# Neighbouring query rows exchanged by DMA between partitions instead of projected a second time

**Profile.** The page is one execution under the profiler, slowest core; times in us unless marked ns, Lnnn a source line. Parts: engine busy times, 40 slices in busy tenths (PEclk is TensorE's granted clock), DMA queues, the critical chain, the costliest instruction groups (busy, mean ns, idle before and its releaser), DMA issues. The chain is left out here.

```text
span 504.8 us, 7901 instructions
## 1 busy us (share of the span) xinstructions
PE 455.7 (90%) x2808; PEld 287.6 (57%) x2808; DVE 367.5 (73%) x670; ACT 271.0 (54%) x520; POOL 202.8 (40%) x234
## 2 busy tenths in 40 slices
PE   4739999899999999999998999999999879988896
PEld 1313347558766876687775455556665446454553
DVE  3799876998799899764787687777647773566624
ACT  3998965448466465242206576767564414333263
POOL 3436934999669936515344380111120011201010
PEclk9879968999999999999999999999999999999999
DMA  9837631554255215768676145550008600291011
GB/s 253 203 115 234 184 106 43 140 176 134 65 144 190 93 61 185 232 199 145 138 144 144 47 112 97 97 97 3 3 23 146 84 3 4 64 163 25 3 45 42
DMA packets 64610, 55.36 MB, mean 110 GB/s; under 512 B 5952, under 2 KB 53296, under 8 KB 64560
## 3 DMA queue, kind: packets, MB, share of 16 engines
q1 hardware_dynamic: 63708, 54.84, 43.9%
q10 hardware_dynamic: 864, 0.03, 0.1%
HBM read 45.48 MB, written 9.08 MB: 108 GB/s over the span
## 5 line engine op out<-in xcount | busy, mean ns | idle before, releaser
L1735 DVE TENSOR_REDUCE mx<-psum 128x2 f32<-128x512 f32 (+1 forms) x192 | 116.3, 642 | 40.8 <-PE psum L712 21.6
L1398 ACT ACTIVATE area<-psum 128x1024 f32<-128x1024 f32 x96 | 90.5, 952 | 66.7 <-PE psum L975 40.2
L1465 POOL TENSOR_TENSOR area<-area 128x1024 f32<-128x1024 f32 x31 | 74.1, 2394 | 41.4 <-DVE psum L1650 26.7
L670 PE MATMUL psum<-xnT,area 128*128 128x256 f32 x352 | 83.6, 386 | 1.0 <-DVE area L1784 1.0
L670 PEld LDWEIGHTS psum<-xnT,area 128*128 128x128 f32 x352 | 66.7, 193 | 17.5 <-issue 7.7
L1650 DVE TENSOR_TENSOR_SCAN psum<-psum,area 128x1024 f32<-128x1024 f32 x32 | 73.3, 2289 | 2.3 <-ACT psum L1168 1.5
L581 PE MATMUL psum<-heads_w,ident 128*128 128x512 f32 x128 | 63.2, 618 | 5.1 <-DVE heads_w L1655 5.1
L1533 POOL TENSOR_SCALAR mr<-mx 128x32 f32<-128x32 f32 x12 | 2.9, 243 | 148.4 <-issue 89.3
L1168 ACT ACTIVATE psum<-area,negA 128x255 f32<-128x255 f32 x128 | 52.9, 461 | 0.0
L712 PE MATMUL psum<-area 72*128 72x256 bf16 x256 | 47.1, 273 | 4.8 <-DVE mx L1735 2.5
L690 PE MATMUL psum<-area 128*128 128x256 f32 x176 | 42.4, 380 | 0.5 <-DVE area L1786 0.5
(11 more groups left out here) (240 smaller groups left out, 707.0 us busy)
## 6 DMA issues: line engine op xcount, KB each, us to landing
area<-bcd SPq DMA_DIRECT2D x64, 256.0 KB, 3.6
kd<-parts SPq DMA_DIRECT2D x18, 256.0 KB, 3.7
area<-kd SPq DMA_DIRECT2D x8, 576.0 KB
area<-qd SPq DMA_DIRECT2D x24, 192.0 KB
area<-q2d SPq DMA_DIRECT2D x8, 384.0 KB
area<-twd SPq DMA_DIRECT2D x14, 128.0 KB, 3.4
qd<-parts SPq DMA_DIRECT2D x12, 128.0 KB, 3.0
q2d<-parts SPq DMA_DIRECT2D x12, 128.0 KB
```

Of the source, the lines that this page charges most:

```text
L670: m = pe.matmul(psum[:, 6 + g % 2, L * n:L * n + L], gate_up_w[:, 4 * f + 2 * n + k, :], xnT[:, k, L * q:L * q + L], start=(k == 0), stop= ...
L1398: act.activation(Pb[2 * (g % 2) + kt][:, 0:2 * wide].rearrange("p (a b) -> p a b", a=2), psum[:, 2 + 2 * kt:4 + 2 * kt, 0:wide], ACT.Exp, ...
L1465: pool.tensor_tensor(dBu[i % 2], w[i // PAIRS].unsqueeze(1).to_broadcast([P, 2, 2, L]), Bs[i % BCR].unsqueeze(2).to_broadcast([P, 2, 2, L] ...
L1735: v.tensor_reduce(mx[:, u % 2, qt, h:h + 2], psum[:, jj, 0:2 * w].rearrange("p (j k) -> p j k", j=2), AX.X, ALU.max).then_inc(S("max"), 1)
```

**Starting point.**

| what | value |
|---|---|
| median of 3 runs | 509.2 us (507.45 to 509.84) |
| profiled execution | 506.74 us, span 504.8 us |
| PE busy | 455.7 us (90%) |
| DVE busy | 367.5 us (73%) |
| ACT busy | 271.0 us (54%) |
| POOL busy | 202.8 us (40%) |
| DMA, whole span | 55.36 MB, mean 110 GB/s |
| mean granted PE clock | 0.975 |

**Reference program.**

```python
def apply_axial_rope(x, pos):
    b, n, h, d = x.shape
    ...
    xr = x.reshape(b, n, h, p, half, 2)
    x1, x2 = (xr[..., 0], xr[..., 1])
    out = jnp.stack([x1 * cos - x2 * sin, x1 * sin + x2 * cos], axis=-1)
    return out.reshape(b, n, h, d)
...
q = (x @ Wq).reshape(b, n, N_HEADS, HEAD_DIM)
...
q = apply_axial_rope(q, pos_map)
k = apply_axial_rope(k, ctx_pos_map)
```

**Modification.** Four of the eight query projections and their copies from PSUM are gone, and with them the load of `wq2` (`wq2` stays as a buffer for routing weights). In their place `swap_rows` copies the odd rows of `qr` onto the even rows of `tmpq_of` and the other way round, from SBUF to SBUF, two transfers of 64 partitions x 2 KB for each half and group. The rotation waits for the exchange. `store_tw(3)` moves ahead of `load_q(1)`.

```diff
-                    load(wq2[:, :, :], "wq2", "ld_late")
...
+            def swap_rows(half, k):
+
+                sp.wait_ge(S("q_out"), 2 * half + k + 1)
+                for n in range(2):
+                    sp.dma_start(tmpq_of[half][n:P:2, k, :], qr[1 - n:P:2, k, 512 * half:512 * half + 512])\
+                      .then_inc(S(f"q_swapped{k}"), 16)
+
             store_k(1)
+            swap_rows(0, 0)
             store_k(2)
             sp.wait_ge(S("k_stored"), 288)
...
             load_q(0)
             sp.wait_ge(S("y_gated"), 4)
             first_k(1)
+            swap_rows(0, 1)
+            store_tw(3)
             load_q(1)
-            store_tw(3)
             store_q(0, 1)
...
             load(wout, "wout", "ld_heads")
+            for k in range(2):
+                swap_rows(1, k)
             for u in range(LAG, UNITS):
...
-            def q_half(half, n, k, at):
+            def q_half(half, k, at):
 
                 for kk in range(2):
-                    m = pe.matmul(bank(at), (wq1, wq2)[n][:, kk, P * k:P * k + P],
+                    m = pe.matmul(bank(at), wq1[:, kk, P * k:P * k + P],
                                   xnT[:, kk, 512 * half:512 * half + 512], start=(kk == 0), stop=(kk == 1))
                 m.then_inc(S("q_proj"), 1)
...
-                        q_half(0, 0, 0, 4)
+                        q_half(0, 0, 4)
...
-                else:
-                    pe.wait_ge(S("q_out"), 1)
-                    q_half(0, 1, 0, 4)
...
-                if f < 2:
-                    q_half(0, f, 1, 2 + f)
+                if f == 0:
+                    q_half(0, 1, 2)
...
-                if 0 <= job < 6:
+                if 0 <= job < 4:
...
-                        q_half(1, job % 2, (job - 2) // 2, 7)
+                        q_half(1, job - 2, 7)
...
             if n == 0:
                 eng.wait_ge(S("k_stored"), 288)
-                eng.wait_ge(S("q_out"), 4 * half + 2 * k + 2)
+                eng.wait_ge(S("q_out"), 2 * half + k + 1)
+                eng.wait_ge(S(f"q_swapped{k}"), 32 * (half + 1))
                 step(eng.tensor_tensor(q, q, cosT[:, hs], ALU.mult))
...
-                dst = tmpq_of[half][:, k, :] if n else qr[:, k, 512 * half:512 * half + 512]
-                act.activation(dst, bank(at), ACT.Copy).then_inc(S("q_out"), 1)
+                act.activation(qr[:, k, 512 * half:512 * half + 512], bank(at), ACT.Copy).then_inc(S("q_out"), 1)
```

More of the change, by code:

```diff
@@ L732, in early_maxima @@
                 if n == 0:
-                    pe.wait_ge(S("q_out"), 4)
+                    pe.wait_ge(S("q_out"), 2)
                 maxima(n)
@@ L750, in _ @@
                         pe.wait_ge(S("n2_out"), 2)
-                        pe.wait_ge(S("ld_late"), 16 * 9)
-                        q_half(0, 0, 0, 4)
+                        pe.wait_ge(S("ld_late"), 16 * 8)
+                        q_half(0, 0, 4)
                     if f < 2:
@@ L826, in turn_maxima @@
                 elif s == LAG + 1:
-                    pe.wait_ge(S("q_out"), 8)
+                    pe.wait_ge(S("q_out"), 4)
                 else:
@@ L927, in side @@
                     if job > 2:
-                        pe.wait_ge(S("q_out"), 4 + job - 2)
+                        pe.wait_ge(S("q_out"), job)
                     if job < 2:
@@ L1064, in turned_out, with q_out @@
                 act.activation(xnT[:, k, 512 * half:512 * half + 512], bank(at), ACT.Copy).then_inc(S("n2_out"), 1)
-            def q_out(half, n, k, at):
-                act.wait_ge(S("q_proj"), 4 * half + 2 * k + n + 1)
-                if half == n == k == 0:
+            def q_out(half, k, at):
+                act.wait_ge(S("q_proj"), 2 * half + k + 1)
+                if half == k == 0:
                     act.wait_ge(S("k_parts"), 6)
-                dst = tmpq_of[half][:, k, :] if n else qr[:, k, 512 * half:512 * half + 512]
-                act.activation(dst, bank(at), ACT.Copy).then_inc(S("q_out"), 1)
+                act.activation(qr[:, k, 512 * half:512 * half + 512], bank(at), ACT.Copy).then_inc(S("q_out"), 1)
             def m_out(u, at):
@@ L1312, in _ @@
                     if q == 2 and f == 10:
-                        q_out(0, 0, 0, 4)
+                        q_out(0, 0, 4)
                 if q < 2:
@@ L1320, in _ @@
                     key_cast(3)
-                if q == 2:
-                    q_out(0, 1, 0, 4)
                 act.preload_act_table_set(LN_EXP)
@@ L1337, in _ @@
                     second_weight(3)
-                if f < 2:
-                    q_out(0, f, 1, 2 + f)
+                if f == 0:
+                    q_out(0, 1, 2)
             act.preload_act_table_set(LN_EXP)
@@ L1383, in side @@
                     turned_out(1, job, 7)
-                if 2 <= job < 6:
-                    q_out(1, job % 2, (job - 2) // 2, 7)
+                if 2 <= job < 4:
+                    q_out(1, job - 2, 7)
             for s in STEPS:
```

**Predicted.** The prediction took TensorE to bound the kernel where the change acts. It summed 509.2 + 3 (first half) - 1.5 (second half) to some 510.5 us, leaned lower for possibly emptier weight-load queues to 510.0 us, range 505.3 to 513.3 us.

**Effect.** Slower: a run takes 2.0% more time than it did.

The changed kernel takes 517.16 us (median of 3, 516.1 to 518.25) against 509.2 us: the ratio is 1.0198, 95% interval 1.0138 to 1.0259 (the two medians alone give 1.016, which lies inside that interval). It is slower by 8 us, and its time lies 3.9 us above the range of the prediction. The profiled executions are 517.16 and 506.74 us long (spans 515.4 and 504.8 us), so the two traces differ by 10.6 us, more than the medians do; the profiled execution of before is shorter than all three timed ones.

A forecast was written before the change was run, and what follows sets the result against it.

The forecast's parts named there:

- 3 us lost in the first half: First half: exchange behind 1.15 MB of loads until about 236 us; GpSimd's rotation and the stage's end some 3 us later.
- 1.5 us gained in the second half: Second half: one removed projection lies ahead of VectorE's rotation; 1.7 us less up to 0.3 us for the exchange.
- The prediction's starting point: From 210 to 256 us: TensorE bounds the kernel, busy 22.0 of 22 us and 23.5 of 24 us.
- The strongest way to the other side: Exchange not held up, landing within 3 us of issue; both halves keep 1.5 to 2 us, time 505.7 us.

**Why the prediction was wrong.**

**The main cause.** Taking four query projections away from TensorE (6.9 us of work) made the kernel 8 us slower, because the exchange that feeds GpSimd's first-half rotation landed behind two loads of 576 KB each. GpSimd's rotation started at 237.94 instead of 232.44 us, its weighted expert blocks came 5.3 us later, and TensorE waited 4.88 us for the first. The stretch from the first query projection to the end of the experts grew from 60.67 to 66.82 us. With the exchange in the first half alone that stretch was 66.15 us and the kernel 1.05% above the one before (interval 0.38 to 1.72%); with it in the second half alone the kernel was 0.37% above (-0.1 to 0.85%). With one load ahead of the exchange instead of two, the stretch was 62.25 us. Set against the prediction's terms, in the traces: 3 us lost in the first half came out as 6.15 us, 1.5 us gained in the second half as nothing, and TensorE's idle time, which had no term, as 2.8 us; another 2.45 us have no known cause.

**The first half: mechanism right, size off.** The prediction said that the exchange waits behind the two loads, that GpSimd's chain starts 3 us later, and that the projections saved on TensorE turn into waiting. The order of events is in the trace, but the start was 5.5 us later (6.4 us, counted from the first query projection) and the stretch 6.15 us longer. The term took 1.15 MB at 146 GB/s from 228 us on, so 236 us, and left the exchange's own time behind the loads out: it landed at 237.9 us. The exchange took 2.0 us with nothing ahead of it, 4.3 us behind one load and 7.3 us behind both. The prediction's starting point, that TensorE bounds the kernel here because it is busy 23.5 of 24 us, holds only in part: in both kernels VectorE updated the residual behind the experts 8.13 us after GpSimd's last weighting, so taking work from TensorE could gain next to nothing unless GpSimd came earlier.

**The second half: the step that failed.** The prediction said that one of the two projections removed there lay ahead of VectorE's rotation and would bring it forward, for a gain of 1.5 us. (With the 3 us lost in the first half the terms add up to 510.7 us, where it says some 510.5.) The order of the program says otherwise: of the four places, the first two lie ahead of the rotation and the last two beside it, and the change keeps the first two filled, the second one with a projection that had stood third. The rotation starts 7.27 us after the first projection in both kernels, and TensorE waits 3.65 us behind it instead of 0.32 us. The gain was zero: with the exchange in the second half alone the rotation still came 18.38 us after the residual behind the experts, against 18.39 us before.

**The term that was missing: the clock.** The prediction's sum gave TensorE's new idle time no cost. Behind the 3.65 us wait the granted clock stood at 0.50 from 300 to 304 us, and the stretch from that rotation to VectorE's next reciprocal grew from 10.99 to 13.75 us. With two idle projections in the place of the removed ones the clock stayed at 1.00 and the stretch was 10.83 us. So a saving beside a longer VectorE chain came out as a loss of 2.8 us in the trace. By the median of the whole kernel those idle projections gave 2.3 us back, with overlapping intervals. Behind the 4.88 us wait for GpSimd the clock fell too, but there it cost next to nothing: with that wait filled by idle projections the clock stayed up, and the stretch only went from 66.82 to 66.12 us, since GpSimd sets its end.

**What stays open.** A further 2.45 us lies between the experts and the second rotation, where the clock stood at 0.50 from 276 to 280 us (20.84 instead of 18.39 us). The stage is longer in the traces of all eight kernels with the exchange in the first half (19.33 to 22.50 us), and not in the kernel before nor in the one with the second half alone (18.39 and 18.38 us). Filling the wait of 4.88 us didn't remove it, and neither did idle projections at all four places (22.50 us). What brings it was not found. Nor is it shown that the kernel before never has it: one execution of it was traced, shorter than its median, and of two of its longer ones (509.2 and 511.0 us) the mean clock was 0.966 and 0.965 against 0.975 in that trace. The exchange between the loads and all four places filled still left the kernel 0.66% above the one before (0.35 to 0.98%).

**The strongest way to the other side.** The prediction's other case was an exchange that isn't held up and a gain of 3.5 us. Issued ahead of both loads, the exchange did land within 2.1 us and GpSimd started 28.17 us after the first query projection, no earlier than before (27.68 us), so the 1.5 to 2 us that this case counted on in the first half weren't there. And TensorE then waited 3.36 us for the query load, and the kernel took 515.24 us. Both transfers are wanted at about the same time by different engines. With the exchange between the two loads TensorE did not wait for the query load, and the kernel took 513.27 us, still 1.31% above the one before (0.66 to 1.96%).

**What to carry to other kernels.**

Price a transfer between partitions by what is on the transfer engines when it is issued, and follow the engine that waits for it to the next thing that TensorE takes from it. Before counting removed TensorE work as a gain, look whether a chain on another engine runs beside it and sets the end of the stage, however busy TensorE is: work taken out there was worth nothing here, and the idle time in its place can cost clock. Compare starts in two traces by their distance from an event that both have. Where a change drops some of a row of like jobs, list which places stay filled, not which jobs go.

**What the runs showed of the hardware.**

A swap of 256 KB between neighbouring partitions, in two transfers, landed 2.0 us after its issue with nothing ahead. The delay grew with the bytes ahead, 4.3 us behind 0.58 MB and 7.3 us behind 1.15 MB, in medians of two transfers; in the last case the transfer engines moved 161 to 179 GB/s. Issued from ScalarE's queue, with the loads in SyncE's, it was 7.2 us, no better. The Trainium skill, "DMA: Bandwidth & Descriptors", section "Issuing engines are not separate DMA queues", states that transfers from any issuer end up on the same 16 engines, so that another issuer saves issue time only; this case's 7.2 beside 7.3 us agrees. The same page, section "Queues, rings and completion order", says that each of those engines takes turns between the queues, a packet at a time. If turns were equal, 256 KB taking turns with the loads would need about twice 256 KB at the 184 GB/s that the kernel with the exchange in ScalarE's queue moved from 230 to 232 us, 2.8 us, and at most the 2.0 us that it took with nothing ahead, so about 5 us by this estimate; the measured 5.9 and 8.4 us for the two transfers are later, and the measurement decides here.

The granted clock fell to 0.50, 1.2 GHz, behind idle times of TensorE of 3.65, 4.88 and 3.36 us, and not behind the 1.75 us that the kernel before has at 268 us. In the changed kernel it did fall where TensorE had waited 1.74 us, at 273 us, which the runs don't explain. In five of the ten traces it also fell somewhere between 470 and 490 us, where no edit acts, and in the other five it stayed at 1.00 there.
